# Moving V's neighbour copies, the global exponent and the splitting of Wo within a fused attention and FFN kernel

## The edit

SP copies both neighbours of V in one go, as soon as it has issued the first turn of the phase that reads them, and loads the weights of the next head behind them; the copy of the global keys stays at the end of the phase before. ScalarE takes the global exponent ahead of the exponent of the eighth step, VectorE takes its reciprocal in the same phase, and GpSimd the product with it behind the split of the weights. The scale of Wo is worked out in phase a = 1 of the pair before the last; GpSimd splits all 16 heads of Wo, in turn with the outputs. The first output product of the last phase uses bank 0 of pj instead of bank 1. The second half's layer norm is made for three tiles and then for the last one. The last pair but one is written out ahead of the last on TensorE and GpSimd instead of being part of the loop.

```diff
@@ -175,9 +175,9 @@
...
         oo = [psum(f"oo{i}", [P, 512]) for i in range(2)]
-        wob = [pj[:, 1, 0:D], pj[:, 1, D:2 * D], pj[:, 0, 0:D], pj[:, 0, D:2 * D],
+        wob = [pj[:, 0, 0:D], pj[:, 0, D:2 * D], pj[:, 1, 0:D], pj[:, 1, D:2 * D],
                tp[0][:, 0:D], tp[1][:, 0:D], oo[0][:, 0:D], oo[1][:, 0:D]]
-        hb = [pj[:, 1, :], pj[:, 0, :], tp[0][:, :], tp[1][:, :]]
+        hb = [pj[:, 0, :], pj[:, 1, :], tp[0][:, :], tp[1][:, :]]
@@ -289,7 +285,7 @@
...
-            return 0 if p is LAST and a == 1 else i % 2
+            return 1 if p is LAST and a == 1 else i % 2
@@ -316,21 +312,18 @@
...
-            def outside(second, a, n):
-                H = ST // 2
-                if not second:
-                    sp.wait_ge(s_vlo, n + 1)
-                    sp.dma_start(vext[0:HALF, a, :, 1:H + 1, :], v[P - HALF:P, a, :, 0:H, :]).then_inc(s_vx[a], 16)
-                    sp.dma_start(vext[HALF:2 * HALF, a, :, 0:H - 1, :], v[0:HALF, a, :, 1:H, :]).then_inc(s_vx[a], 16)
-                    for l in range(2):
-                        sp.dma_start(vext[2 * HALF:EXT, a, l, :, :],
-                                     v[0:NG, a, l, 0:1, :].to_broadcast([NG, ST, DH])).then_inc(s_vx[a], 16)
-                else:
-                    sp.wait_ge(s_vlo, n + 2)
-                    sp.dma_start(vext[0:HALF, a, :, H + 1:ST, :], v[P - HALF:P, a, :, H:ST - 1, :]).then_inc(s_vx2[a], 16)
-                    sp.dma_start(vext[HALF:2 * HALF, a, :, H - 1:ST - 1, :], v[0:HALF, a, :, H:ST, :]).then_inc(s_vx2[a], 16)
+            def globalvalues(a, n):
+                sp.wait_ge(s_vlo, n + 1)
+                for l in range(2):
+                    sp.dma_start(vext[2 * HALF:EXT, a, l, :, :],
+                                 v[0:NG, a, l, 0:1, :].to_broadcast([NG, ST, DH])).then_inc(s_vx[a], 16)
+            def besidevalues(a, n):
+                sp.wait_ge(s_vlo, n)
+                sp.dma_start(vext[0:HALF, a, :, 1:ST, :], v[P - HALF:P, a, :, 0:ST - 1, :]).then_inc(s_vx[a], 16)
+                sp.dma_start(vext[HALF:2 * HALF, a, :, 0:ST - 1, :], v[0:HALF, a, :, 1:ST, :]).then_inc(s_vx[a], 16)
@@ -354,18 +347,19 @@
...
                                      w2_in[c * P:(c + 1) * P, n * D:(n + 1) * D]).then_inc(s_w12[1], 16)
-                    if s == 2 and loads:
+                    if s == 0:
+                        besidevalues(a, vs(p, a, 0))
+                    if s == 0 and loads:
...
                         load(p * 2 + a + 3, 1 - a)
-                    if projects and s in (5 + a, 7):
-                        outside(s == 7, 1 - a, vs(p, a, 0))
+                    if projects and s == 5 + a:
+                        globalvalues(1 - a, vs(p, a, 0))
...
             sp.wait_ge(s_z, 3)
-            outside(False, 0, 0)
-            outside(True, 0, 0)
...
             load(2, 0)
+            globalvalues(0, 0)
@@ -458,14 +452,15 @@
...
             def outputweights(i):
-                hs = slice(i * 3, i * 3 + 3)
+                hs = slice(i * 3, min(i * 3 + 3, NH))
+                n = hs.stop - hs.start
...
                     pool.wait_ge(s_wopl, i * 3)
-                by = wos[:, hs].rearrange("p (m n) -> p m n", n=1).to_broadcast([P, 3, D])
-                nc.gpsimd.tensor_tensor(wsc[:, :, :], wo_st[:, hs, :], by, ALU.mult).then_inc(s_wopl, 1)
+                by = wos[:, hs].rearrange("p (m n) -> p m n", n=1).to_broadcast([P, n, D])
+                nc.gpsimd.tensor_tensor(wsc[:, 0:n, :], wo_st[:, hs, :], by, ALU.mult).then_inc(s_wopl, 1)
...
                 pool.wait_ge(s_wopl, i * 3 + 2)
-                nc.gpsimd.tensor_tensor(wo_sp[:, 1, hs, :], wsc[:, :, :], wo_sp[:, 0, hs, :], ALU.subtract).then_inc(s_wopl, 1)
+                nc.gpsimd.tensor_tensor(wo_sp[:, 1, hs, :], wsc[:, 0:n, :], wo_sp[:, 0, hs, :], ALU.subtract).then_inc(s_wopl, 1)
@@ -480,11 +475,11 @@
...
             def phase(p, a, work):
-                if a == 1:
-                    globalnorm(p)
...
                 work()
+                if a == 0:
+                    globalnorm(p)
@@ -499,31 +494,43 @@
...
             pair(0)
-            with pool.Fori(1, LAST) as p:
+            with pool.Fori(1, LAST - 1) as p:
...
             nc.gpsimd.memset(halfs[:, :], 0.5).then_inc(s_mask, 1)
+            phase(LAST - 1, 0, lambda: nexthead(NH - 2, 0, blk(LAST - 1, 0, 0)))
+            rowscales(NH - 1, 1)
+            pool.wait_ge(s_womx, NPAIR)
+            pool.wait_ge(s_inv, 5 * NH)
+            nc.gpsimd.tensor_tensor(woz[:, :], wom[:, :], invv[:, :], ALU.mult).then_inc(s_womx, 1)
+            split(NH - 1, 1, blk(LAST - 1, 1, 0))
+            outputs(LAST - 1, 0, 1)
...
             outputweights(0)
+            outputs(LAST - 1, 1, 0)
+            outputweights(1)
             outputs(LAST - 1, 1, 1)
-            outputweights(1)
+            outputweights(2)
+            globalnorm(LAST)
             outputs(LAST, 0, 0)
-            globalnorm(LAST)
-            outputweights(2)
+            outputweights(3)
             outputs(LAST, 0, 1)
+            outputweights(4)
+            outputweights(5)
...
                 pool.wait_ge(s_ln, n)
-                nc.gpsimd.tensor_tensor(sd[:, half], ve[:, half], halfs[:, :], ALU.pow).then_inc(s_sq, 1)
-            for half in range(2):
-                root(13 + 6 * half, slice(half * 4, half * 4 + 4))
-                pool.wait_ge(s_wo, 48)
-                for t in range(half * 4, half * 4 + 4):
-                    pool.wait_ge(s_xn, ST + t + 1)
+                nc.gpsimd.tensor_tensor(sd[:, half], ve[:, half], halfs[:, 0:half.stop - half.start], ALU.pow).then_inc(s_sq, 1)
+            pool.wait_ge(s_wo, 48)
+            for n, half, ready in ((13, slice(0, 4), 4), (19, slice(4, 7), 0), (25, slice(7, 8), 8)):
+                root(n, half)
+                if ready:
+                    pool.wait_ge(s_xn, ST + ready)
+                for t in range(ready - 4 if ready else 0, ready):
@@ -598,27 +605,17 @@
...
                         high(p, a, s + 1)
+                    if a == 0 and s == 7:
+                        act.wait_ge(s_gm, p * 4 + 4)
+                        nc.scalar.activation(ge[:, :], ge[:, :], ACT.Exp, bias=gb[:, :], scale=scg[:, 1:2],
+                                             accum_out=grs[:, :]).then_inc(s_ge, 1)
...
                         outcopy(p - 1 + a, 1 - a, 1)
-                    if a == 0 and s == 7:
-                        act.wait_ge(s_gm, p * 4 + 4)
-                        nc.scalar.activation(ge[:, :], ge[:, :], ACT.Exp, bias=gb[:, :], scale=scg[:, 1:2],
-                                             accum_out=grs[:, :]).then_inc(s_ge, 1)
-                    if p is LAST:
-                        wohi(s - 3 if a == 0 else s + 5)
-            def wohi(j):
-                h = WOP + j
-                if WOP <= h < NH:
-                    act.wait_ge(s_womx, NPAIR + 4)
-                    nc.scalar.activation(wo_sp[:, 0, h, :], wo_st[:, h, :], ACT.Copy, scale=wos[:, h:h + 1]).then_inc(s_wohi, 1)
@@ -818,14 +815,11 @@
...
                 if i == "o":
-                    wolargest(NH - 2)
                     V.tensor_reduce(gs[:, 4:5], b1c[:, :], AX.X, ALU.max, apply_absolute_value=True).then_inc(s_gs, 1)
-                elif i == "m":
-                    dve.wait_ge(s_womx, NPAIR)
-                    dve.wait_ge(s_inv, 5 * NH)
-                    V.tensor_tensor(woz[:, :], wom[:, :], invv[:, :], ALU.mult).then_inc(s_womx, 1)
+                elif i == "b":
...
                     V.tensor_scalar(g2[:, 0:1], gs[:, 4:5], float(D), None, ALU.max).then_inc(s_gs, 1)
+                elif i == "m":
@@ -849,13 +843,6 @@
...
-            def wolo(j):
-                h = WOP + j
-                if WOP <= h < NH:
-                    dve.wait_ge(s_wohi, j + 1)
-                    V.scalar_tensor_tensor(wo_sp[:, 1, h, :], wo_st[:, h, :], wos[:, h:h + 1], wo_sp[:, 0, h, :],
-                                           ALU.mult, ALU.subtract).then_inc(s_wolo, 1)
@@ -896,18 +883,20 @@
...
                         loopbroad(i, p * 2 + a + 2, a)
-                    elif a == 0:
-                        lastscales(i)
...
                         dve.wait_ge(s_sc, p * 2 + a + 2)
-                    if s in (0, 2) and follows:
+                    if s in (0, 2) and splits:
...
                         prepares(0 if s == 0 else 4)
+                    if p is LAST - 1 and a == 1 and s in (4, 6):
+                        dve.wait_ge(s_s, unit(p, a, s + 2) + 1)
+                        lastscales(0 if s == 4 else 4)
@@ -918,23 +907,30 @@
...
                         prepares(1)
+                    if p is LAST - 1 and a == 1 and s == 4:
+                        lastscales(1)
...
                         prepares(2)
-                    if s == 2 and not splits:
-                        prepares(5)
-                    if a == 1 and s == 0:
+                    if p is LAST - 1 and a == 1 and s in (4, 6):
```

(87 more changed lines are left out.)

## The program it belongs to

```python
def attention(x):                      # x: layer-normed, (1, 1024, 256)
    q, k, v = (split_heads(x @ W) for W in (Wq, Wk, Wv))       # 16 heads, 128 each
    local = abs(q_pos - k_pos) < 32
    glob = (q_pos < 16) | (k_pos < 16)
    scores = q @ k.T * 128 ** -0.5 + where(local | glob, 0, -inf)
    return merge_heads(softmax(scores) @ v) @ Wo

def bit_quant(w):
    scale = maximum(mean(abs(w)), 1e-8)
    return clip(round(w / scale), -1, 1)

def ffn(x):
    return gelu(x @ bit_quant(w1).T + b1) @ bit_quant(w2).T + b2

x = x + attention(layernorm(x))
x = x + ffn(layernorm(x))
```

## Where the time went without the edit

| | before |
|---|---|
| median of the runs | 398.71 us |
| the profiled execution's own time | 398.81 us |
| its span in the profile | 397.0 us |
| TensorE matmuls busy (PE) | 341.5 us, 86% |
| VectorE (DVE) / ScalarE (ACT) / GpSimd (POOL) busy | 293.5 / 229.6 / 172.8 us |
| PE busy in 84 to 126, 126 to 168, 168 to 210, 210 to 252 us | 38.5, 38.7, 39.7, 38.7 us |
| PE busy in 273 to 294, 294 to 300, 300 to 305, 305 to 310 us | 17.3, 4.8, 1.7, 5.0 us |
| mean granted TensorE clock in those four (1.00 is full) | 0.98, 0.79, 0.84, 0.82 |
| PE waits for the turned probabilities (pt from ph), 84 to 252 us | 6.7 us in 6 waits |
| a copy into vext, from issue to landing, median | 1.9 to 2.1 us |
| GpSimd's share of a group of three heads of Wo | 1.47 + 1.47 + 1.70 us |

### Profiler output for the unedited kernel

The page is one execution under the profiler, slowest core; times in us unless marked ns, Lnnn a source line. Parts: engine busy times, 40 slices in busy tenths (PEclk is TensorE's granted clock), DMA queues, the critical chain, the costliest instruction groups (busy, mean ns, idle before and its releaser), DMA issues. The chain is left out here.

```text
span 397.0 us, 12403 instructions
## 1 busy us (share of the span) xinstructions
PE 341.5 (86%) x4309; PEld 255.2 (64%) x4309; DVE 293.5 (74%) x922; ACT 229.6 (58%) x612; POOL 172.8 (44%) x200
## 2 busy tenths in 40 slices
PE   0674988989989999898898989899885999999776
PEld 0352657666866857676685777658564988876535
DVE  5963777787878878877886887789895784555681
ACT  1343676768777776866777677677654532224170
POOL 3240536264836537474562746547385500300300
PEclk9996999999999999999999999999988999999999
DMA  8502466453554546345445544955523210000002
GB/s 247 164 19 52 93 98 110 84 123 77 115 112 85 111 90 130 83 96 126 83 95 108 121 93 83 204 131 137 106 46 66 49 34 2 2 0 2 27 2 79
DMA packets 98092, 34.59 MB, mean 87 GB/s; under 512 B 75408, under 2 KB 98064, under 8 KB 98064
## 3 DMA queue, kind: packets, MB, share of 16 engines
q1 hardware_dynamic: 97248, 33.84, 39.7%
q10 hardware_dynamic: 816, 0.39, 0.4%
HBM read 11.67 MB, written 1.05 MB: 32 GB/s over the span
## 5 line engine op out<-in xcount | busy, mean ns | idle before, releaser
L1155 PE MATMUL pj<-xT,wsp 128*128 128x512 f16 x384 | 97.2, 390 | 6.6 <-DVE q L787 4.4
L1155 PEld LDWEIGHTS pj<-xT,wsp 128*128 128x128 f16 x384 | 34.7, 99 | 42.1 <-DVE q L787 5.8
L477 POOL CAST ot<-of 128x512 f32 (+3 forms) x30 | 18.5, 616 | 86.7 <-ACT of L581 86.0
L1194 PE MATMUL oo<-pt,v 128*128 128x128 f16 (+1 forms) x384 | 42.1, 218 | 11.8 <-DMA pt<-ph 11.5
L1162 PE MATMUL pj<-wsp,xT 128*128 128x128 f16 x768 | 49.3, 222 | 1.4 <-DVE v L787 1.4
L1162 PEld LDWEIGHTS pj<-wsp,xT 128*128 128x128 f16 x768 | 45.3, 99 | 1.8 <-DVE v L787 1.6
L1194 PE MATMUL oo<-pt,vext 80*128 80x128 f16 (+1 forms) x384 | 42.4, 218 | 0.0
L565 ACT ACTIVATE ss<-ss,mn 128x208 f32<-128x208 f32 x64 | 26.1, 408 | 27.6 <-DVE mn L797 27.5
L565 ACT ACTIVATE tp<-tp,mn 128x208 f32<-128x208 f32 x64 | 26.1, 408 | 24.5 <-DVE mn L797 24.1
L797 DVE CUSTOM_DVE_ANT_0 tp<-tp,mask,sc 128x208 f32<-128x208 f32 x64 | 27.9, 437 | 14.5 <-PE tp L1179 13.0
L480 POOL TENSOR_TENSOR ot<-of,ot 128x512 f32 (+3 forms) x30 | 34.2, 1142 | 7.5 <-POOL ot L477 7.5
(11 more groups left out here) (175 smaller groups left out, 745.5 us busy)
## 6 DMA issues: line engine op xcount, KB each, us to landing
wo_st<-in_L_attn_Wo_dram SPq DMA_DIRECT2D x1, 2048.0 KB, 11.4
vext<-v SPq DMA_DIRECT2D x32, 64.0 KB, 2.1
wst<-in_L_attn_Wk_dram SPq DMA_DIRECT2D x15, 128.0 KB, 2.3
wst<-in_L_attn_Wq_dram SPq DMA_DIRECT2D x15, 128.0 KB, 2.3
wst<-in_L_attn_Wv_dram SPq DMA_DIRECT2D x15, 128.0 KB, 2.4
vext<-v SPq DMA_DIRECT2D x32, 48.0 KB, 2.0
x_sb<-_attn_hidden_states_dram SPq DMA_DIRECT2D x2, 512.0 KB, 5.3
vext<-v SPq DMA_DIRECT2D x32, 32.0 KB, 2.1
```

The lines of the kernel that those rows point to most:

```text
L477: nc.gpsimd.tensor_copy(o[:, 0, :], of[:, quad, lo:512]).then_inc(s_ohi, 1)
L1155: last = mm(bk[bank], wsp[:, a, lw, m, c, :], xT[:, c, lx, i * 512:(i + 1) * 512], start=n == 0, stop=n == len(passes) - 1)
L1194: last = mm(dst, w, m, start=i == 0, stop=i == 5)
```

## Measured

New time over old: 0.9913, so faster.

The changed kernel takes 397.38 us (median of 20 runs, 394.96 to 402.93), the kernel before 401.62 us (median of 20, 398.56 to 403.57). The ratio is 0.9913, 95% interval 0.9889 to 0.9938: 0.9% shorter, about 3.5 us. (The medians are of all runs; the ratio leaves disturbed ones out.) The profiled execution took 394.96 us, with a span of 393.0 us, 4.0 less than before.

A forecast was written before the change was run, and what follows sets the result against it. TensorE was taken as busy 38.5 to 39.7 of every 42 us in the loop, idling more from 273 to 310 us. Gains 3 + 2 + 1.8 + 1.5, about 8 us, cut to 6.5, gave 392.2 us, range 386.5 to 398.

The forecast's parts named there:

- Odd phases lose 0.5 to 1 us because the copies land about 4 us after the turn; even ones win; 1.5 us are won in the loop.: Loop: even phases' 1.09 us wait mostly goes, odd phases lose 0.5 to 1 us; 0.2 us won per pair, eight pairs.
- Strongest way to the other side: every attend over 0.8 us later, 12 us lost.: Copies queue behind the whole transpose, delaying sixteen attends; 12 us lost against 7 won gives 404 us; chance of slower 0.11.
- the 4.57 us at 303.34: Last phase: first output product waits for Q's low part in bank 1; called the kernel's largest wait, removed by bank 0.
- 0.4 us won at the global transposes in each pair.: Loop, odd phases: 0.4 us won at the global transposes, set against 0.5 to 1 us lost to the copies.
- About 5 us won in the last pair.: 273 to 310 us: about 3 us at the first output product, 2 us from Wo's earlier scale, shorter queues and clock.
- 1.8 us won at the second norm.: Last layer norm: one tile instead of four before the transposes, three aggregations fewer; 1.8 us out of a 2.58 us wait.
- 1.5 us for GpSimd's longer share: Deduction for GpSimd's longer share of Wo, lowering the summed gain from about 8 us to 6.5.

## Afterwards

### Why the prediction had the direction, but not where the time is

**The main cause of the measured outcome** is that moving V's neighbour copies behind the first turn of a phase takes back most of what the rest of the change gains. With these copies alone put back where they were, the changed kernel takes 381.30 us (ratio 0.9526), 19 us less than the kernel before; with them moved it takes 397.38 us (0.9913). So the move costs 16 us. Nearly all the gain comes from three small parts (head 2's weights loaded early, all weights loaded at step 0, the global exponent with its new bias operation): put into the kernel before by themselves, they give 384.52 us (0.9605), about 16 us. What the rest adds to them (the scale and split of Wo, the banks, the last pairs, the new norm) is the 3 us or so between 0.9605 and 0.9526, and those intervals overlap (0.953 to 0.968 and 0.9482 to 0.957).

**The prediction had the direction, and 392.2 us from 398.71 for the kernel before**, a gain of 6.5 us; the ratio gives 3.5 us. That the sum came as near as this is luck: its two largest misses, 6.6 us won at the start and 5 us lost in the loop, have opposite signs. Point by point:

1. *Odd phases lose 0.5 to 1 us because the copies land about 4 us after the turn; even ones win; 1.5 us are won in the loop.* This is the step that failed. The mechanism was right (the product comes 4.4 us after the turn in the trace, before the change 3.1) but its size was not: the odd phase waits 1.4 us, not 0.5 to 1, and the even one still 0.65, now because the copies land at about 211.4 us although the turn goes out at 207.06. From phase 1 to 13 the kernel is 4.95 us slower, not 1.5 faster, and in that stretch the move of the copies costs 10.5 us (209.9 against 199.4 with them put back); a pair takes 34.17 us against 32.89. Two costs were left out. In the pair before the last, a load of the FFN's weights goes out between the turn and the copies and puts them 0.6 us later; the wait in its odd phase is 2.58 us, and the stretch from phase 12 to 13 loses 2.33 us against the kernel before. And TensorE's granted clock stands at half speed (1.2 GHz) for 3 to 4 us after four of the waits, those of 1.94, 1.46, 1.77 and 2.58 us at phases 1, 7, 12 and 13, which costs up to 1.7 us each time. Not every long wait does it: after 1.94 us at phase 3 and 1.50 us at phase 5 the clock stayed full, and why is open.

2. *Strongest way to the other side: every attend over 0.8 us later, 12 us lost.* The size was nearly this, 16 us, but not the form: even phases wait less than before (0.65 us against 1.09), odd ones 1.4 us more, and the reduced clock comes on top. The sum did not turn over only because the gains were larger too, 19 us and not 7.

3. *Left out: the order at the start.* The diff puts head 2's weights ahead of the wait for V. Alone this gives 6.1 us (394.24 us, ratio 0.9848): before, VectorE idled 4.14 us for them up to 34.6 us, TensorE waited 5.08 us for VectorE's result, and its mean granted clock was 0.57 from 33 to 41 us. The prediction called the 4.57 us at 303.34 the largest wait of the kernel; this one of 5.08 us at 35.71 is longer. It looked only at the loop, the last pair and the last norm.

4. *0.4 us won at the global transposes in each pair.* Undersized: the exponent's part gives 1.06 us a pair (34.09 to 33.03). It takes away TensorE's waits for Q's and V's low parts as well (3.2 and 0.6 us from 84 to 252), but only with the new bias operation; with the order alone a pair takes 33.69. The old operation, with two input tensors of 64x1 in SBUF, did not end before GpSimd's subtraction beside it did (1.13 us, both at 190.9); the new one takes 0.25 us beside the same subtraction. The Trainium skill (SBUF — State Buffer, section "Who interferes with whom") says that a VectorE instruction with two SBUF inputs contends with a GpSimd instruction that reads SBUF; the trace agrees, as the old operation took 0.20 us both times that GpSimd was idle.

5. *About 5 us won in the last pair.* The time up to the last phase's first attention product was won, 7.24 us, and given back within the phase, 7.03 us. The wait of 4.57 us for Q's low part went, and one of 4.46 us for the ternary weights came, with TensorE at half clock for most of the 7 us after it (mean 0.60 from 314 to 321 us). VectorE's ternary operations take 0.81 and 1.39 us as a mean beside GpSimd's split of Wo, 0.56 and 0.75 without it; with heads 9 to 15 left unsplit that stretch is 4.3 us shorter. The forecast took off 1.5 us for GpSimd's longer share, without saying where it would fall; it fell on VectorE's speed.

6. *1.8 us won at the second norm.* The sum was near, 2.28 us, but not all by the forecast's mechanism: with the norm made for four tiles at once again, 1.3 us of it are lost. The other 1.0 us fits b2's additions no longer running beside VectorE's norm (four tiles take 1.38 us in place of 2.19), which no run tests alone.

**Open**: what makes TensorE's further waits in the last phase; why whole copies ahead of the turn (374.07 us) beat the copies in halves at their old place (381.30) by 7 us. The even phases' wait of 1.0 us for pt is gone there, which fits the 0.73 us a pair, but 3 us of the gain lie in the last pair, where nothing was tested. The early load, the exponent and the loads at step 0 give 6.1, 5.5 and 2.3 us alone, 13.9 in all, and about 16 together; the interval of the three together (ratio 0.953 to 0.968, 13 to 19 us) holds both.

### What to carry to other kernels

Where one engine issues transfers in program order, don't put a transfer behind the one that its consumer waits for anyway, even if the queue looks free: count from the first issue to the last landing and compare it with the time at which the consumer would start (here the product came 4.4 us after the turn, and 3.1 us after it before the change). Read a diff for every moved wait, the start of the kernel included, and look at the longest waits of the whole trace first. Where work moves to GpSimd, price it also by what VectorE does at the same time.

### What was not expected of the hardware

- A VectorE operation on 64x1 elements with two input tensors in SBUF took 0.20 us both times that GpSimd was idle and 0.63 to 1.43 us the other six times, beside GpSimd's operations. As a tensor_scalar with two scalar operands it took 0.25 to 0.26 us in all eight pairs.
- tensor_scalar on 128x512 (float32 to float16) went from 0.48 to as much as 1.23 us beside GpSimd, scalar_tensor_tensor from 0.75 to 2.01 us; GpSimd's own 1.47 us rose to 1.91 at most.
- In the changed kernel TensorE's granted clock stood at 1.2 GHz for 3 to 4 us after four waits of 1.46 to 2.58 us in the loop. Other waits of 1.4 to 1.9 us (at 92.5, 126.1, 194.6 and 228.2 us) left it at 2.4 GHz, and so did one of 2.09 us at 62.4 us in the kernel with the exponent's part alone. The length of the wait alone doesn't tell which.
